# Fused transformer block: doubled latent buffers, bulk loads moved to ScalarE's DMA queue, row maxima in one transfer, some steps of the attention reordered

**Profiler page.** One profiled execution on the slowest core, in us unless ns is written; L12 is line 12 of the kernel. 1 busy time (PEld: TensorE's weight loads), 2 busy tenths in 40 slices (PEclk: granted clock), 3 DMA queues, 4 the chain that ended last, 5 costly groups with the idle time before them and its releaser, 6 DMA issues.

```text
span 769.2 us, 12510 instructions
## 1 busy us (share of the span) xinstructions
PE 732.6 (95%) x4260; PEld 598.6 (78%) x4260; DVE 473.8 (62%) x840; ACT 364.6 (47%) x696; POOL 281.2 (37%) x250
## 2 busy tenths in 40 slices
PE   8779999899999999999889999999999999999997
PEld 8766767676776866766568888888788888888886
DVE  5788868787786867866746353534565664536233
ACT  3548566666657657465754233332233333333221
POOL 7676767576675766564732000000001000000000
PEclk9999999999999999999999999999999999999999
DMA  9143424224142232414201300000000000000000
GB/s 303 27 118 83 110 54 119 45 67 119 37 125 54 59 105 50 109 46 115 55 15 49 138 1 1 0 0 1 1 1 0 1 1 0 28 1 27 1 28 28
DMA packets 51785, 40.79 MB, mean 53 GB/s; under 512 B 32401, under 2 KB 40209, under 8 KB 51601
## 3 DMA queue, kind: packets, MB, share of 16 engines
q1 hardware_dynamic: 51584, 39.75, 19.1%
q10 hardware_dynamic: 144, 0.33, 0.1%
HBM read 26.16 MB, written 2.23 MB: 37 GB/s over the span
## 4 chain that ended last, share of the span: by engine, by line
PE 87%; DVE 7%; issue 4%; POOL 1%; ACT 0%; DVEq 0%; SPq 0%; ACTq 0%; POOLq 0%
PE ps L83 20%; PE ps L84 20%; PE ps L85 19%; PE ps L439 8%; PE ps L422 7%; PE ps L396 3%; PE ps L295 3%; DVE Qt L926 2%; PE ps L384 1%; DVE negmax L907 1%; PE ps L383 1%; PE ps L301 1%; PE ps L589 1%; DVE QT_lo L813 1%; PE ps L330 1%
## 5 line engine op out<-in xcount | busy, mean ns | idle before, releaser
L1057 DVE SCALAR_TENSOR_TENSOR htmp<-ps,silu 128x512 f32<-128x512 f32 x64 | 44.3, 692 | 141.0 <-PE ps L85 131.5
L907 DVE TENSOR_REDUCE negmax<-ps 128x4 fp32r<-128x1024 f32 x64 | 78.2, 1222 | 62.8 <-PE ps L396 62.0
L1257 POOL TENSOR_TENSOR mrstd<-mvare,half 128x4 f32<-128x4 f32 x12 | 16.4, 1367 | 265.7 <-DVE mvare L1034 265.7
L626 ACT ACTIVATE H_hi<-htmp 128x512 fp32r<-128x512 f32 x80 | 50.6, 632 | 128.2 <-DVE htmp L1057 128.2
L774 ACT ACTIVATE silu<-ps 128x512 f32<-128x512 f32 x80 | 47.8, 598 | 106.4 <-PE ps L85 106.4
L1170 POOL TENSOR_TENSOR Qt<-Qt,turned 128x512 f32<-128x512 f32 x64 | 83.3, 1301 | 30.5 <-issue 19.9
L1218 POOL TENSOR_TENSOR rows_s<-rows_s,sprod 128x768 f32<-128x768 f32 x40 | 75.3, 1882 | 44.2 <-ACT sprod L626 44.2
L675 ACT ACTIVATE E<-ps 128x512 f32<-128x512 f32 x128 | 72.4, 591 | 20.7 <-PE ps L85 15.7
L926 DVE TENSOR_TENSOR Qt<-ps,cs_s 64x1024 f32<-64x1024 f32 x63 | 77.4, 1228 | 2.9 <-PE ps L384 1.0
L84 PE MATMUL ps<-Wd_lo,H_hi 128*128 128x256 f32 x256 | 72.4, 283 | 0.0
L85 PE MATMUL ps<-Wd_hi,H_lo 128*128 128x256 f32 x256 | 72.4, 283 | 0.0
(11 more groups left out here) (164 smaller groups left out, 1863.9 us busy)
## 6 DMA issues: line engine op xcount, KB each, us to landing
rB<-rdram SPq DMA_DIRECT2D x64, 128.0 KB, 3.0
turned<-Qt SPq DMA_DIRECT2D x126, 64.0 KB, 2.0
basis_s<-in_basis SPq DMA_DIRECT2D x8, 768.0 KB, 4.3
Wn<-rows_s SPq DMA_DIRECT2D x8, 384.0 KB, 5.7
X<-in_x SPq DMA_DIRECT2D x8, 256.0 KB, 3.2
QT_hi<-negmax SPq DMA_DIRECT2D x128, 1.0 KB, 2.0
wo_s<-in_wo SPq DMA_DIRECT2D x4, 512.0 KB, 4.0
out_x<-X SPq DMA_DIRECT2D x4, 512.0 KB, 2.9
```

The costliest lines, as they stand in the source:

```text
L626: return act.activation(dst, src, ACT.Copy, **kw)
L907: dve.tensor_reduce(negmax[:, n % 2, :, :], ps[:, 0:2, :].rearrange("p i (j k) -> p i j k", k=SEQ), AX.X, ALU.max, negate=True).then_inc(m ...
```

**Starting point.**

| what | value |
|---|---|
| time, median of 3 runs | 773.79 us (773.04 to 775.78) |
| the profiled execution's own time | 771.42 us |
| its span | 769.2 us |
| busy PE / DVE / ACT / POOL in the span | 95% / 62% / 47% / 37% |
| mean granted TensorE clock | 0.996 of full speed |
| chain that ended last: PE, DVE, issue | 87%, 7%, 4% |
| attention stage | about 0 to 405 us |

**Computes.**

```
x: [8, 256, 256] f32          # 8 batch entries of 256 tokens, width 256; 16 heads, latents of 192 (query) and 64 (key, value)
h = layernorm(x)
q_latent = layernorm(h @ q_a_w.T, q_a_ln_w, q_a_ln_b)
q = concat(q_latent @ q_b_w.T, rope(q_latent @ q_rope_w.T))
kv_latent, k_rope = split(h @ kv_a_w.T);  kv_latent = layernorm(kv_latent, ...)
k_nope, v = split(kv_latent @ kv_b_w.T)
probs = softmax(q @ concat(k_nope, rope(k_rope)).T / sqrt(192))
x = x + (probs @ v) @ o_w.T
x = x + ffn(layernorm(x))     # gate, up and down weights are cubic splines of control points
x = x + gated_linear(layernorm(x))
x = x + ffn(layernorm(x))
```

**Change tried.** The transposed query latents get two buffers, chosen by the parity of the batch entry, so that `split_q` on ScalarE waits for the queries of the entry before the last. VectorE makes the low query part of pair n + 2 at the end of step n's main work, in place of that of pair n + 1 at the start of step n; on ScalarE `split_q` follows `q_split`. The loads of basis and control points, the stores of the spline rows, the loads of x and of the output weights are issued by ScalarE in place of SyncE. The row scores take the queries in another order (each partition holds two neighbouring query rows, a weight load of every fourth element in place of every second), and so one DMA of 16 bytes a partition carries both halves of the maxima. The output joins and their copies run one step later. In the last four steps the key scores come after values and output.

```diff
--- before.py
+++ after.py
@@ -130,8 +130,8 @@
         cosT = one(attn, "cosT", [P, TT, ROPE])
         sinT = one(attn, "sinT", [P, TT, ROPE])
         xaT = pair(attn, "xaT", [P, KT, SEQ])
-        ql1 = pair(attn, "ql1", [P, SEQ])
-        ql2 = one(attn, "ql2", [P, SEQ], F32R)
+        ql1 = pair(attn, "ql1", [P, 2, SEQ])
+        ql2 = one(attn, "ql2", [P, 2, SEQ], F32R)
         zq = one(attn, "zq", [P, TT, QL])
         xn = one(attn, "xn", [P, TT, HID])
         kr = one(attn, "kr", [P, TT, 2, ROPE])
@@ -369,6 +369,8 @@
             def query(t, dq, bank=Q):
 
                 idx = dq % PAIRS
+                par = (t.b + dq // PAIRS) % 2
+                z_hi, z_lo, z2 = ql1[0][:, par, :], ql1[1][:, par, :], ql2[:, par, :]
                 if idx == 0:
                     t.need(pe, f_lo, 5, 5 * (dq // 8) + (5 if dq else 4))
                 if t.b == 0 and dq in (0, 4):
@@ -379,9 +381,9 @@
                     t.need(pe, qnope_done, 8, dq)
                 for j in range(2):
                     h, cols = 2 * idx + j, bank[:, j * SEQ:(j + 1) * SEQ]
-                    f32r_matmul3(pe, cols, Wq1[0][:, h, :], Wq1[1][:, h, :], ql1[0][:], ql1[1][:], True, False)
-                    pe.matmul(cols, lhsT=Wq2s[:, h, :], rhs=ql2[:], start=False, stop=False, skip_group_check=True)
-                    last = pe.matmul(cols, lhsT=Wq2l[:, h, :], rhs=ql2[:], start=False, stop=True, skip_group_check=True)
+                    f32r_matmul3(pe, cols, Wq1[0][:, h, :], Wq1[1][:, h, :], z_hi, z_lo, True, False)
+                    pe.matmul(cols, lhsT=Wq2s[:, h, :], rhs=z2, start=False, stop=False, skip_group_check=True)
+                    last = pe.matmul(cols, lhsT=Wq2l[:, h, :], rhs=z2, start=False, stop=True, skip_group_check=True)
                 last.then_inc(q_full, 1)
 
             def row_scores(n, i):
@@ -393,7 +395,7 @@
                 if n > 0:
                     pe.wait_ge(max_done, n)
                 for j in range(2):
-                    last = pe.matmul(S1[i][:, j * SEQ:(j + 1) * SEQ], lhsT=QT[0][:, slot, i * P:(i + 1) * P, j],
+                    last = pe.matmul(S1[i][:, j * SEQ:(j + 1) * SEQ], lhsT=QT[0][:, slot, :, j].rearrange("p (q i) -> p i q", i=TT)[:, i, :],
                                      rhs=kT[0][:, b % 2, :], start=True, stop=True)
                 last.then_inc(s1_full, 1)
 
@@ -401,7 +403,7 @@
 
                 b, slot = n // PAIRS, n % RING
                 pe.wait_ge(qT_lo, n + 1)
-                pe.wait_ge(row_set[n % 2], 32 * (n // 2 + 1))
+                pe.wait_ge(row_set[n % 2], 16 * (n // 2 + 1))
                 if n > 0:
                     pe.wait_ge(exp_done, 2 * n + k - 1)
                 else:
@@ -477,21 +479,23 @@
                     key_scores(n, 1)
                 if n + LEAD < LAST:
                     query(t, s + LEAD)
-                if 0 < n < LAST and n % 2 == 0:
+                if 0 < n < LAST - 4 and n % 2 == 0:
                     key_scores(n, 0)
                     key_scores(n, 1)
+                if n == PAIRS // 2 + 2:
+                    join_output(3)
                 if n % 2 == 0 and 0 <= n // 2 - 1 < GROUPS:
                     values(n // 2 - 1)
                 if n % 2 == 0 and 0 <= (n - 6) // 2:
                     output((n - 6) // 2)
-                if 0 < n < LAST and n % 2 == 1:
+                if 0 < n < LAST and (n % 2 == 1 or n >= LAST - 4):
                     key_scores(n, 0)
                     key_scores(n, 1)
                 if n == 1:
                     latents(t, 1, 0)
                     latents(t, 1, 1, O)
-                if 2 <= n <= PAIRS // 2 + 1:
-                    join_output(n - 2)
+                if 3 <= n <= PAIRS // 2 + 1:
+                    join_output(n - 3)
                 if s == 4 and b + 2 < NB:
                     turn_x(t, 2)
                 if s == 5 and b + 2 < NB:
@@ -643,10 +647,10 @@
 
             def split_q(t, dj, bank=F, sooner=0):
                 t.need(act, f_full, 5, 5 * dj + 5 - sooner)
-                if dj:
-                    t.need(act, q_full, 8, 8)
-                copy(ql1[0][:], bank[:, 0:SEQ])
-                copy(ql2[0:QK2, :], bank[0:QK2, SEQ:2 * SEQ]).then_inc(f_hi, 1)
+                t.need(act, q_full, 8, 8 * (dj - 1))
+                par = (t.b + dj) % 2
+                copy(ql1[0][:, par, :], bank[:, 0:SEQ])
+                copy(ql2[0:QK2, par, :], bank[0:QK2, SEQ:2 * SEQ]).then_inc(f_hi, 1)
 
             def query_weights_rope(g):
 
@@ -693,6 +697,31 @@
                 for w in range(3):
                     last = copy((rows_s if m == 0 else sprod)[:, w, :], basis_s[:, m, :], scale=ctrl_s[:, w, m:m + 1])
                 last.then_inc(tap_mul, 1)
+
+            def load_taps(b):
+
+                if b > 0:
+                    act.wait_ge(tap_mul, b * TAPS)
+                act.dma_start(basis_s[:].rearrange("p m c -> p (m c)"), basis[b]).then_inc(basis_loaded, 16)
+                act.dma_start(ctrl_s[:], ctrl[b]).then_inc(basis_loaded, 16)
+
+            def rows(b):
+
+                if b == 0:
+                    act.wait_ge(bo_kept, PAIRS // 2)
+                act.wait_ge(tap_add, (b + 1) * (TAPS - 1))
+                act.dma_start(Wn[:, :, b, :], rows_s[:]).then_inc(rows_kept, 16)
+
+            def next_x(b):
+
+                tiles = slice(b * TT, (b + 1) * TT)
+                act.dma_start(X[:, :].rearrange("p (t d) -> p t d", d=HID)[:, tiles, :],
+                              x.rearrange("t p d -> p t d")[:, tiles, :]).then_inc(x_loaded[b], 16)
+
+            def output_heads(r):
+
+                heads = slice(4 * r, 4 * r + 4)
+                act.dma_start(wo_s[:, heads, :], wo[:, heads, :]).then_inc(o_loaded[r], 16)
 
             def q_nope(t, dq, bank=Q):
                 t.need(act, q_full, 8, dq + 1)
@@ -719,31 +748,43 @@
                     split_x(t, 1)
                 if s == 2 and 1 <= b < NB - 1:
                     split_k(t, 1)
-                if s == 3 and 1 <= b < NB - 1:
-                    split_q(t, 1)
                 if n == 3:
                     split_k(t, 1)
                     split_q(t, 1, U)
-                if 3 <= n <= PAIRS // 2 + 2:
-                    output_weights(n - 3)
+                if 4 <= n <= PAIRS // 2 + 2:
+                    output_weights(n - 4)
                 if n + 2 < LAST:
                     q_split(n + 2)
+                if n < 4:
+                    output_heads(n)
+                if n == 1:
+                    next_x(2)
+                if s == 5 and b + 3 < NB:
+                    next_x(b + 3)
+                if s == 0 and b >= 1 and n < LAST:
+                    rows(b - 1)
+                if s == 3 and 1 <= b < NB - 1:
+                    split_q(t, 1)
                 if s == 5 and b + 2 < NB:
                     split_x(t, 2)
                 if n + LEAD < LAST:
                     q_nope(t, s + LEAD)
+                if n == PAIRS // 2 + 2:
+                    output_weights(3)
+                if s == 7 and n + 1 < LAST:
+                    load_taps(b + 1)
                 if s == 2 and b >= 1 and b + 2 < NB:
                     x_norm(t, 2)
                 taps = [m for m in range(TAPS) if n < LAST and tap_step(b, m) == s]
                 for m in taps:
                     if n % 2 == 0 and s > 0:
                         tap_products(t, m)
-                if 0 < n < LAST and n % 2 == 0:
+                if 0 < n < LAST - 4 and n % 2 == 0:
                     exps(n, 0)
                     exps(n, 1)
                 if n % 2 == 0 and 0 <= n // 2 - 1 < GROUPS:
                     u_copy(n // 2 - 1)
-                if 0 < n < LAST and n % 2 == 1:
+                if 0 < n < LAST and (n % 2 == 1 or n >= LAST - 4):
                     exps(n, 0)
                     exps(n, 1)
                 for m in taps:
@@ -751,6 +792,8 @@
                         tap_products(t, m)
                 if n == 3:
                     x_norm(t, 2)
+                if n == LAST - 1:
+                    rows(NB - 1)
                 if n == LAST:
                     split_mx(Step(0, 0), 0, 0)
                 for u in units_at(n):
@@ -790,6 +833,7 @@
             query_weights_rope(0)
             query_weights(0, 0)
             query_weights(0, 1)
+            load_taps(0)
             split_q(t0, 0, ST0, 1)
             split_k(t0, 0, 1)
             x_norm(t0, 1)
@@ -875,8 +919,9 @@
 
             def split_q(t, dj, bank=F, sooner=0):
                 t.need(dve, f_hi, 3, 3 * dj + 3 - sooner)
-                minus(ql1[1][:], bank[:, 0:SEQ], ql1[0][:])
-                minus(ql2[QK2:P, :], bank[0:QK2, SEQ:2 * SEQ], ql2[0:QK2, :]).then_inc(f_lo, 1)
+                par = (t.b + dj) % 2
+                minus(ql1[1][:, par, :], bank[:, 0:SEQ], ql1[0][:, par, :])
+                minus(ql2[QK2:P, par, :], bank[0:QK2, SEQ:2 * SEQ], ql2[0:QK2, par, :]).then_inc(f_lo, 1)
 
             def query_weights(g, part):
 
@@ -891,6 +936,7 @@
 
```

(42 more changed lines are left out.)

**After the run.** Slower: a run takes 1.2% more time than it did.

The changed kernel takes 783.73 us (median of 4 runs, 781.39 to 786.2) beside 774.78 us of the kernel before (4 runs, 773.04 to 775.94): ratio 1.0118, 95% interval 1.007 to 1.0165. It is slower by 9 us, a little over 1%, where a gain of 10 us to 764 us had been forecast.

What follows compares the result with a forecast made beforehand. TensorE was taken to bound the attention, with at most 20.3 us of idle time to remove. The terms 5 + 2 + 4 + 1 - 2 gave a 10 us gain, to 764 us, range 756 to 774 us.

Steps and rivals of the forecast that it cites:

- the strongest way to a slower kernel: Row scores' weight loads at the wider stride: 60 ns more for each of 228 matmuls, 14 us; chance of slower 0.11.
- 5 of 7.7 us: Wait ahead of the key scores: bulk transfers on ScalarE's queue and one transfer of maxima give back 5 us.
- the 2 us for making the low query part earlier: Wait ahead of the key scores ended by the low query part: 2 of 3.4 us back.
- the term of 5 us: Key scores' wait, read as a queue on SyncE: 5 of 7.7 us expected back.
- 4 of 7.3 us: Wait ahead of the query products, once a batch entry: two latent buffers give back 4 us.
- The last steps: Idle time of TensorE in the last steps, 1.8 us: about 1 us expected back.
- The 2 us for ScalarE's issuing: Cost on ScalarE: issuing time and waits of a store of rows can hold up its exponentials, 2 us.
- The output joins a step later: Output joins moved one step later: counted as zero.
- the four gains: Key scores' queue wait 5 us, earlier low query part 2, query products' wait 4, last steps 1.

**Why the prediction was wrong.**

**The main cause.** The row scores' weight loads. In the changed kernel they take every fourth 4-byte element of the transposed queries in place of every second; a load takes 329 ns and not 196 (medians), a row score 405 ns and not 306 (means over all 256), and TensorE, which bounds the attention, is busy for 25 us more. This order alone, put into the kernel before, took 785.8 us beside 773.78. The other way round, with the bulk transfers on SyncE's queue, undoing the order and the single transfer of maxima took the kernel from 779.16 to 767.07 us. It is not the only cause. With the order and the single transfer undone and all else as changed, the kernel took 786.99 us and won nothing, for a second cause, the early bulk load described below, then came out in full. Each of the two alone makes the kernel slower than before (779.16 us with the new order, 786.99 us with the early load, beside 773.5 and 773.8), and together they hide each other in part. Without both the change was a gain of 7 to 10 us.

**The weight loads were taken as free.** The sum of the prediction had no term for them. They stood only as the strongest way to a slower kernel, sized at 60 ns for each row score, 14 us, with a chance of 0.11 for slower altogether. The measured size is 99 ns a row score, 25 us of TensorE's time over 256 of them, of which 8 us (the order alone, in the kernel before) to 11 us (with the single transfer of maxima) went into idle time that was there anyway. This is the main step that failed. TensorE was busy for 95% of the span before, so a slower load had little idle time to hide in, and the diff had the new step in plain sight.

**The bulk transfers on ScalarE's queue were to give back 5 of 7.7 us of waiting ahead of the key scores.** The prediction read that wait as one for a place in SyncE's queue: the maxima stood behind the issue of the bulk store. The trace of the kernel before shows a wait for a landing. At one change of entry, first the row of the maxima that were sent from 178.59 us on (for the very next key scores, not the next but one), then the landing of the second of the two transfers, issued at 179.23:

```profile
...
175.75 1.22 DVE L907 TENSOR_REDUCE negmax<-ps 128x4 fp32r<-128x1024 f32 x1
```

```profile
...
DMA to landing us min/median/max: 4.6/4.6/4.6
```

They were ready at 176.97 us and sent 1.6 us later, so there was a queue; but it was the landing at 183.83 that let the key scores start at 183.92, 4.6 us from the issue where the median is 2.0, beside a 768 KB load issued at 175.08 and a 384 KB store issued at 176.21. With the bulk transfers on ScalarE's queue and the load well timed, the maxima were sent 0.1 us after they were ready and took 6.5 us to land. From ready to landed it was 6.9 us before and 7.3 us there, and TensorE's idle time ahead of the key scores between 60 and 386 us was 11.5 us, with the bulk transfers on SyncE's queue 10.9, before the change 11.2. Nothing of the 5 us came back, nor of the 2 us for making the low query part earlier: the waits that the profile puts down to that part (3.4 us before) also ended 0.09 us after a transfer of maxima had landed, and 0.3 to 0.8 us after the low part was ready.

**The second cause: the load came one transfer too early.** The change issues the 768 KB load of the basis just ahead of the maxima of a new entry's first pair, whose key scores TensorE reaches after row scores and query products alone. In the kernel before SyncE's own program had put it behind them, so that it met the maxima of the second pair, whose key scores come after the value and output products too. The small transfer is slow either way (6.1 and 6.5 us with the bulk transfers on ScalarE's queue); what counts is how much work TensorE has until it needs it, 3.2 us in the one case and 5.1 in the other. With the row order undone, the kernel took 786.99 us with the load early, 763.92 us with the load left on ScalarE's queue and issued later, and 767.07 us with all bulk transfers on SyncE's. So it is the order in time that costs, and not the queue.

Between the profiled spans of the kernels of 786.99 and 763.92 us, 785.3 and 761.8 us, 13.6 us are less idling of TensorE, 8.5 of them ahead of the key scores (11.7 against 20.2 us) and 2.9 ahead of the query products, whose cause no run separates. The other 9.9 us are less busy time: after a pause of 2.9 us the granted clock was 0.63 of 2.4 GHz over 4 us, and over the whole span it is 0.979 against 0.992.

The later load also spares the 4 KB write of the inverse sums, for which SyncE waits before it sends anything more: issued 0.7 us behind the load it took 4.6 to 5.7 us in the changed kernel, ahead of the load 1.6 to 3.0 in the kernel before, and SyncE's waits for it were 26.1 against 2.7 us. The maxima that this delayed were not those for which the key scores waited. No run delays the write alone, so it is the trace and not an experiment that tells the two apart.

In the changed kernel the second cause adds little to the time, 4.6 us by the medians of two separate sets (783.73 against 779.16 us with the bulk on SyncE) and 3.3 us when each is taken against its own kernel before: the slower row scores leave TensorE 4.3 us of work behind the transfer in place of 3.2, and fill most of the pause.

**That a queue of its own would shelter the small transfers** was the thought behind the term of 5 us. The maxima went on SyncE's queue and the load on ScalarE's, and they still took 4.9 to 5.9 us beside it in the changed kernel. The Trainium skill, "DMA: Bandwidth & Descriptors", Queues, rings and completion order, says that each DMA engine serves the queue rows in turn, a whole packet of each. A turn in every round did not bring a small transfer home early here: at each of the seven changes of entry the small write landed 1.2 to 2.0 us after the load had. Why it took that long, no run here shows.

**The second buffer of latents was to give back 4 of 7.3 us.** The wait did go as forecast: between 60 and 386 us it was 3.4 to 3.7 us in the kernels of 764 and 767 us. With the old wait put back into the kernel of 786.99 us, the idling ahead of the query products was 16.0 us over the whole span, and 10.9 with the buffer. In the time nothing could be seen there (786.99 and 784.14 us). What the buffer is worth in the kernel of 767 us was not measured. The last steps were to give 1 us: the wait of 1.8 us ahead of their key scores fell to 0.5 us or less. So of the four gains two came, 5 us in all; that the rest of the change was worth 7 to 10 us, near the 10 us of the sum, does not bear out the sum, and is in part luck.

**The 2 us for ScalarE's issuing** were not seen: the kernel with the bulk transfers on its queue and well timed took 763.92 us, no longer than the one with them on SyncE's, 767.07 us (762.31 to 771.87).

**The output joins a step later, counted as zero.** In the start a wait of TensorE for the weights of the joins, 3.2 us long before, is gone. In its place one wait for the normalised latents, 1.4 us before, has grown (us in total, times, longest):

```profile
...
PE ps L295 <- POOL zq L1211: 5.4, 1, 5.4
```

It stands, 5.3 to 6.4 us long, in every kernel that has the joins and VectorE's new order, those of 764 us and of 787 us alike, so it explains no difference among them. Whether undoing the joins or VectorE's new order would win it back was not tried.

**What to carry to other kernels.**

When TensorE bounds a stage, look first at the element step of every weight load that a diff touches: here four elements of 4 bytes in place of two cost 25 us of its time to save one small DMA a step. When a wait ends with a DMA, ask whether it is one for the issue or for the landing: another queue helps the first alone, and here the second was the longer. When a bulk DMA moves, find the small DMAs in flight beside it, and issue the bulk where the bounding engine has the most work left before it needs them. A wait removed pays only if the engine does not stand still elsewhere for longer.

**What the runs showed of the hardware.**

A load of 128 f32r columns took 188 ns contiguous, 196 ns at a step of two elements, 329 ns at a step of four. A slower load stretched its matmul group too: 256 row scores went from 47.1 to 73.9 us in the kernel before, 105 ns for each load that was 133 ns longer. A transfer of 1 or 2 KB between places in SBUF took 2.0 to 2.4 us in the median, and 4.4 to 6.8 us when issued up to 2.7 us after a 768 KB load on another queue; a 4 KB write to memory took 1.6 us in the median and 4.5 to 5.7 us when issued 0.7 to 1.9 us after such a load. Two losses that both hold up TensorE did not add: 12.1 us for the row order with the single transfer alone and 19.9 us for the early bulk load alone, 32 us in all, made 16.7 us together (779.16, 786.99 and 783.73 us against 767.07).
